# Values projected feature-major, the mask added on VectorE, and a new order of the attention steps, in a fused FFN-attention-FFN layer

### What is the reference?

```python
def ffn(x, W_r, W_k, W_v, mu_r, mu_k):            # x (4, 4096, 1024), float32, weights 1024x1024
    x_prev = concat([zeros, x[:, :-1]], axis=1)
    xr = mu_r * x + (1 - mu_r) * x_prev
    xk = mu_k * x + (1 - mu_k) * x_prev
    return sigmoid(xr @ W_r) * (square(relu(xk @ W_k)) @ W_v)

def attn(x):                                       # 16 heads of 64
    q, k, v = (x @ Wq.T + bq) / 8, x @ Wk.T + bk, x @ Wv.T + bv
    scores = q @ k.T + mask    # a row sees its chunk of 10 and 25 tokens back
    return softmax(scores) @ v @ Wo.T + bo

x = x + 0.5 * ffn(layernorm(x))
x = x + attn(layernorm(x))
x = x + 0.5 * ffn(layernorm(x))
```

### What does the change do?

- Values are projected as weights times activations, feature-major, into VT (high and low), per supertile in three parts: tokens of the first half (8 groups of 24 matmuls), and the two quarters after it (4 groups each, with two output chunks, 48 matmuls). For each attention unit TensorE transposes the window's 4 chunks, high and low, and VectorE copies them into one of three small value buffers (vtr). GpSimd carries the last 28 tokens of VT over to the next supertile, where before it carried the normalised activations.
- The mask is added on VectorE, from PSUM into the float32 score buffer, as a step of its own (score), ahead of the maximum (smax); the exponentials run in place in that buffer. The low part of the probabilities (slo) is a step of its own too.
- The sums over the eight chunks in the layer norm are adds of halves instead of strided reductions.
- Four staging buffers for weights instead of two, a stage each up to four quarters ahead, and the splits placed earlier.
- The order in attention: scores of the next unit ahead of the normalisation of this one, three places for fillers, and the second half of the next unit's exponentials behind pv. In the first supertile queries and values come ahead of the first scores.
- The value bias goes through wo as one more column of its first products, not as 192 one-column matmuls.

```diff
+def vt_tokens(s, part):
+
+    if part == 0:
+        return span(s, "at", 0)
+    return (400 * s + 200, 400 * s + 300) if part == 1 else (400 * s + 300, span(s, "at", 1)[1])
+
+
+def vt_chunks(part, g):
+
+    return [g] if part == 0 else [2 * g, 2 * g + 1]
+
+
+def vt_part(b):
+
+    return max(0, min(b - 4 * supertile(b) - 1, 2))
...
     for i, (b, u) in enumerate(units):
-        k = len(fill[i]) // 2
-        one, two = fill[i][:k], fill[i][k:]
-        nxt = units[i + 1] if i + 1 < len(units) else None
-        out.append(("soft", b, u))
-        if nxt:
-            out.append(("score",) + nxt)
-        if (b - 4 * s, u) == (3, 0):
-            one, two = one[:1] + ln3[1:3] + one[1:], two[:1] + ln3[3:4] + two[1:]
-        if (b - 4 * s, u) == (3, 1):
-            one = ln3[6:7] + one
-        out += one + [("tr", b, u)]
-        if nxt:
-            out.append(("exp",) + nxt + (0,))
-        out += two[:len(two) // 2]
-        if nxt:
-            out.append(("exp",) + nxt + (1,))
-        out += two[len(two) // 2:] + [("pv", b, u)]
-        if (b - 4 * s, u) == (2, 1):
-            out += [("cmask", 0)] * (s == 0) + ln3[:1]
-        if (b - 4 * s, u) == (3, 0):
-            out += ln3[4:6]
+        one, two, three = fill[i]
+        after = (lambda *steps: list(steps)) if i + 1 < len(units) else (lambda *steps: [])
+        nxt = units[(i + 1) % len(units)]
+        out += after(("score",) + nxt) + [("soft", b, u)] + one[:1] + [("slo", b, u)] + one[1:]
+        out += after(("smax",) + nxt) + two + [("vtr", b, u), ("tr", b, u)]
+        out += after(("exp",) + nxt + (0,)) + three + [("pv", b, u)] + after(("exp",) + nxt + (1,))
     return out + lay(ln3[7:], groups_of("wo", s, 1), range(NCH))
 
 
+def fillers(s, q, v0, v1, v2, wo, ln3):
+
+
+    b = 4 * s
+    first = [("score", b, 0)] + softmax(b, 0)
+    last = [[wo[2:4], wo[4:6], wo[6:] + ln3[:1]],
+            [v2[:1] + ln3[1:2], v2[1:2], ln3[2:3]],
+            [ln3[3:4] + v2[2:3], v2[3:] + ln3[4:6], ln3[6:7]]]
+    if s == 0:
+        fill = [[v1[:1], v1[1:2], []], [v1[2:3], [], []], [[], v1[3:], []], [[], [], []], [[], wo[:1], wo[1:2]]]
+        return q + v0 + first + [("cast", 0)], fill + last
+    fill = [[v0[6:7], v0[7:], q[:2]], [q[2:3], q[3:4], q[4:5]], [q[5:6], q[6:7], q[7:]],
+            [v1[:1], v1[1:2], v1[2:3]], [v1[3:], wo[:1], wo[1:2]]]
+    return v0[:4] + first + v0[4:6], fill + last
...
+FIRST = [0, 1, 3, 5, 7, 9, 11]
...
-    out = [("x", 0, 0), ("stage", 0), ("stage", 1)]
+    out = [("x", 0, 0)] + [("stage", n) for n in range(4)] + [("x", 0, 1)]
     ln = ln_chain(0, "f1", 0)
-    out += ln[:3] + [("consts", 0)] + ln[3:4] + [("split", 0), ("stage", 2)] + ln[4:7]
-    out += ln[7:14] + [("split", 1), ("stage", 3), ("x", 0, 1)] + ln[14:]
+    out += ln[:3] + [("consts", 0)] + ln[3:4] + [("split", 0), ("stage", 4)] + ln[4:]
     for s in range(NST):
         first = groups_of("r", s, "f1", 0)
         if s == 0:
             first += groups_of("k", s, "f1", 0)
-            for k, at in enumerate((1, 4, 7, 11, 15, 19)):
-                first[at:at] = [("split", 2 + k), ("stage", 4 + k)]
+            for k, at in enumerate(FIRST):
+                first[at + 2 * k:at + 2 * k] = [("split", 1 + k), ("stage", 5 + k)]
...
+FASTER = 20
+
+
+def staged_after(n):
+
+    return [n + 4] if n + 4 < STAGED else []
...
-        at = max(place[last[n - SLOTS]], at + PACE) if n < STAGED else place[last[n - SLOTS]]
+        at = max(place[last[n - SLOTS]], at + (PACE if n < FASTER else 2)) if n < STAGED else place[last[n - SLOTS]]
...
+    VT = [at(region[1], 2 * NCH * VW * i, "VT%d" % i, [128, NCH * VW], BF16) for i in range(2)]
+    Vb = [at(region[0], 2048 * j, "V%d" % j, [128, 1024], BF16) for j in range(3)]
...
+    am = [at(late, 10624 + 4 * NCH * QW[0] * i, "am%d" % i, [128, 2 * NCH * QW[i]], BF16) for i in range(2)]
+    stg = [at(late, 8192 * i, "stg%d" % i, [128, 2048], F32) for i in range(3)]
+    stg += [at(X[2], 0, "stg3", [128, 2048], F32)]
...
+            elif kind == "vt":
+                _, s, part, g = st
+                lo, hi = vt_tokens(s, part)
+                a, m = tcol(s, "at", lo), hi - lo
+                t.wait_ge(ln_done, 2 * s + (1 if part == 0 else 2))
+                for k, dj in enumerate(vt_chunks(part, g)):
+                    last = products(st, bank[:, k * m:k * m + m], lambda ci: thi(ci, a, a + m),
+                                    lambda ci: tch(lo2, ci, a, a + m), dj=dj)
+                last.then_inc(vt_mm, 1)
+            elif kind == "vtr":
+                _, b, u = st
+                s, w0 = supertile(b), window(b)
+                part = vt_part(b)
+                t.wait_ge(vt_lo, n("vt", s, part, (4 if part == 0 else 2) * (u + 1) - 1))
+                t.wait_ge(vrestored, s)
+                for reg in range(2):
+                    for c in range(4):
+                        last = eng.transpose(bank.ap().bitcast(BF16)[:, 512 * reg + 128 * c:512 * reg + 128 * c + 128],
+                                             vtch(reg, 4 * u + c, s, w0, w0 + 128), idt)
+                last.then_inc(vtr_mm, 1)
...
-                t.wait_ge(expd, 2 * (NTH[st] - 1))
-                m0 = 128 + 512 * (0 if b == 0 else 2 if b == NBLKS - 1 else 1)
-                for par in range(2):
-                    eng.matmul(sc[0:nq, 512 * par:512 * par + 512], idt[:, 0:nq], masks[:, m0:m0 + 512],
-                               start=True, stop=False)
...
-                                              start=False, stop=(pp == 3 and i == 2), tile_position=(p0, 0))
+                                              start=(i == 0), stop=(i == 2), tile_position=(p0, 0))
...
+                if s == h == 0:
+                    m += 1
+                    t.wait_ge(bv_cast, 2)
...
-                a_.wait_ge(trl_mm, n("score", b, u) - 2)
-                if s:
-                    a_.wait_ge(y_out[(2 * s + 2) % 3], 16 * ((2 * s - 1) // 3 + 1))
                 for e in range(4 * par, 4 * par + 4):
-                    last = eng.activation(out=sb[0:nq, 128 * e:128 * e + 128], in_=sc[0:nq, 128 * e:128 * e + 128],
+                    last = eng.activation(out=sb[0:nq, 128 * e:128 * e + 128], in_=sb[0:nq, 128 * e:128 * e + 128],
...
-                eng.tensor_reduce(out=sumb[NTH[st] % 2][:, 0:m],
-                                  in_=xv(s, h, a, a + m).rearrange("p c t -> p t c"),
-                                  axis=AX.X, op=ALU.add).then_inc(summed, 1)
+                pair = xpair.ap()[:, 0:2 * XW].rearrange("p (c t) -> p c t", c=2)[:, :, 0:m]
+                x3 = xv(s, h, a, a + m)
+                v.wait_ge(summed, NTH[st] - 1)
+                eng.tensor_tensor(out=pair, in0=x3[:, 0:2], in1=x3[:, 2:4], op=ALU.add).then_inc(sum_part, 1)
+                for i in (1, 2):
+                    v.wait_ge(sum_part, 3 * NTH[st] - 3 + i)
+                    eng.tensor_tensor(out=pair, in0=pair, in1=x3[:, 2 + 2 * i:4 + 2 * i], op=ALU.add).then_inc(sum_part, 1)
+                v.wait_ge(sum_part, 3 * NTH[st])
+                eng.tensor_tensor(out=sumb[NTH[st] % 2][:, 0:m], in0=xpair[:, 0:m], in1=xpair[:, XW:XW + m],
+                                  op=ALU.add).then_inc(summed, 1)
...
-                eng.tensor_reduce(out=sqsb[NTH[st] % 2][:, 0:m], in_=c3(square[h], 0, m).rearrange("p c t -> p t c"),
-                                  axis=AX.X, op=ALU.add).then_inc(sqsummed, 1)
+                for i, half in enumerate((4, 2)):
+                    v.wait_ge(sq_part, 2 * NTH[st] - 2 + i)
+                    eng.tensor_tensor(out=square3(h, 0, half, m), in0=square3(h, 0, half, m),
+                                      in1=square3(h, half, 2 * half, m), op=ALU.add).then_inc(sq_part, 1)
+                v.wait_ge(sq_part, 2 * NTH[st])
+                eng.tensor_tensor(out=sqsb[NTH[st] % 2][:, 0:m], in0=square3(h, 0, 1, m)[:, 0], in1=square3(h, 1, 2, m)[:, 0],
+                                  op=ALU.add).then_inc(sqsummed, 1)
...
+            elif kind == "vtr":
+                _, b, u = st
+                v.wait_ge(vtr_mm, NTH[st])
+                v.wait_ge(pv_mm, NTH[st] - 3)
+                v.wait_ge(v_mm, n("v", supertile(b), "f1", 0, NCH - 1))
+                eng.tensor_copy(out=Vb[unit(b, u) % 3][:, :],
+                                in_=dense[BANK[st]].ap().bitcast(BF16)).then_inc(vtr_ev, 1)
...
             elif kind == "score":
                 _, b, u = st
-                nq = queries(b)[1]
-                mx = smx[unit(b, u) % 2]
-                scv = sc.ap()[0:nq, :].rearrange("p (e t) -> p e t", e=8)
+                s, nq, sb = supertile(b), queries(b)[1], s32of(b, u)
+                m0 = 128 + 128 * (0 if b == 0 else 2 if b == NBLKS - 1 else 1)
                 v.wait_ge(score_mm, NTH[st])
+                v.wait_ge(trl_mm, NTH[st] - 2)
+                v.wait_ge(probs_lo2, NTH[st] - 2)
+                if s == 0:
+                    v.wait_ge(split_lo, STAGED)
+                else:
```

(144 more changed lines are left out.)

125 lines of the change are left out of this document (55 added, 70 removed).

### What does the profiler show before the change?

The page is one execution under the profiler, slowest core; times in us unless marked ns, Lnnn a source line. Parts: engine busy times, 40 slices in busy tenths (PEclk is TensorE's granted clock), DMA queues, the critical chain, the costliest instruction groups (busy, mean ns, idle before and its releaser), DMA issues.

```text
span 2126.3 us, 56416 instructions; the slowest of 8 cores (2119.7 to 2126.3 us)
## 1 busy us (share of the span) xinstructions
PE 1968.9 (93%) x22380; PEld 1851.0 (87%) x22380; DVE 1052.3 (49%) x1570; ACT 767.0 (36%) x2119; POOL 391.0 (18%) x580
## 2 busy tenths in 40 slices
PE   2798988999999989999998999999899999998898
PEld 1788967999999879999987999998789998987797
DVE  5656446637343464635346554444553735245531
ACT  3543343434323333432243434224333422243331
POOL 2311011223100122221011323101122321011130
PEclk9999988999999999999999999999999999999999
DMA  3667651334333042624222363422133524220421
GB/s 111 208 199 239 200 197 41 136 118 168 123 117 135 26 175 81 206 81 160 81 81 100 105 196 102 161 92 107 60 116 115 176 84 155 81 81 2 159 80 36
DMA packets 53999, 260.05 MB, mean 122 GB/s; under 512 B 4000, under 2 KB 24496, under 8 KB 24560
## 3 DMA queue, kind: packets, MB, share of 16 engines
q1 hardware_dynamic: 49600, 226.64, 32.6%
q0 software_dynamic: 4144, 29.82, 3.5%
HBM read 218.68 MB, written 37.76 MB: 121 GB/s over the span
## 4 chain that ended last, share of the span: by engine, by line
PE 76%; DVE 9%; issue 5%; ACT 5%; DMA 2%; POOL 2%; DVEq 0%; ACTq 0%; POOLq 0%; SPq 0%
PE dense L510 60%; PE dense L579 10%; DVE sqsb L851 2%; DVE sumb L826 2%; PE sc L604 1%; PE dense L639 1%; DVE T L842 1%; ACT w L679 1%; POOL plo L1036 1%; PE sc L596 1%; DMA stg<-wfk 1%; PE trl L624 1%; ACT sq L692 1%; DVE dmx L881 1%; DVE xmx L884 1%
## 5 line engine op out<-in xcount | busy, mean ns | idle before, releaser
L510 PE MATMUL dense<-xrh,w 128*128 128x200 bf16 (+2 forms) x5120 | 701.6, 253 | 39.0 <-POOL xrl L1000 26.1
L510 PE MATMUL dense<-xrl,w 128*128 128x200 bf16 (+2 forms) x2560 | 646.7, 253 | 0.0
L510 PEld LDWEIGHTS dense<-xrh,w 128*128 128x128 bf16 x5120 | 476.4, 98 | 57.1 <-issue 50.2
L510 PE MATMUL dense<-T,w 128*128 128x200 bf16 (+3 forms) x2560 | 356.1, 254 | 0.0
L510 PE MATMUL dense<-xkh,w 128*128 128x200 bf16 (+2 forms) x2560 | 349.8, 253 | 5.2 <-ACT T L723 4.4
L510 PE MATMUL dense<-xkl,w 128*128 128x200 bf16 (+2 forms) x1280 | 323.3, 253 | 0.0
L510 PE MATMUL dense<-lo,w 128*128 128x200 bf16 (+3 forms) x1280 | 320.9, 251 | 0.0
L510 PEld LDWEIGHTS dense<-xrl,w 128*128 128x128 bf16 x2560 | 251.0, 98 | 4.3
L510 PEld LDWEIGHTS dense<-xkh,w 128*128 128x128 bf16 x2560 | 238.3, 98 | 9.3 <-issue 5.9
L579 PE MATMUL dense<-w,T 128*128 128x256 bf16 x1344 | 242.9, 287 | 0.0
L510 PEld LDWEIGHTS dense<-T,w 128*128 128x128 bf16 x2560 | 235.3, 96 | 5.1
(11 more groups left out here) (96 smaller groups left out, 2407.8 us busy)
## 6 DMA issues: line engine op xcount, KB each, us to landing
w<-sc_wfr SPq DMA_DIRECT2D x36, 1024.0 KB, 5.4
w<-sc_wfk SPq DMA_DIRECT2D x36, 1024.0 KB, 5.8
w<-sc_wfv SPq DMA_DIRECT2D x36, 1024.0 KB, 5.4
w<-sc_wak SPq DMA_DIRECT2D x16, 1024.0 KB, 5.5
w<-sc_wq SPq DMA_DIRECT2D x16, 1024.0 KB, 5.5
w<-sc_wav SPq DMA_DIRECT2D x16, 1024.0 KB, 5.5
w<-sc_wo SPq DMA_DIRECT2D x16, 1024.0 KB, 5.7
y<-X SPq DMA_DIRECT2D x9, 800.0 KB, 6.9
```

The lines of the kernel that those rows point to most:

```text
L510: last = eng.matmul(out_ap, weight(step, 0, reg, ci, d0, 128), rhs, start=(ci == 0 and j == 0), stop=(ci == NCH - 1 and j == 2))
```

### How long did it take before?

| | |
|---|---|
| median of 3 timed runs | 2257.2 us (2150.32 to 2323.56) |
| the profiled execution | 2128.18 us |
| its span, slowest of 8 cores | 2126.3 us |
| PE busy | 1968.9 us, 93% |
| weight loads (PEld) busy | 1851.0 us, 87% |
| VectorE busy | 1052.3 us, 49% |
| ScalarE busy | 767.0 us, 36% |
| GpSimd busy | 391.0 us, 18% |
| granted TensorE clock, mean of the core | 0.974 |
| HBM traffic over the span | 121 GB/s |
| chain that ended last, by engine | PE 76%, DVE 9%, issue 5%, ACT 5%, DMA 2%, POOL 2% |

### What was predicted before the run?

TensorE was taken to bound the kernel, 93% busy in the second supertile's attention. 2128 - 62 - 20 - 10 + 25 = 2061 us, put at 2070 us because timed executions lay above the profiled one; range 2010 to 2160 us.

### Did it help?

Change in run time: -3.0%.

| | before | after |
|---|---|---|
| timed runs, median | 2203.76 us (4 runs, 2131.16 to 2323.56) | 2105.23 us (4 runs, 2068.43 to 2282.88) |
| the profiled execution | 2128.18 us | 2069.9 us |
| its span | 2126.3 us | 2068.5 us |
| PE busy | 1968.9 us | 1912.1 us |
| VectorE busy | 1052.3 us | 1066.4 us |

The changed kernel takes 0.9703 of the time before, 95% interval 0.966 to 0.9746: 3.0% faster. In some executions of either kernel the cores of one die had a lower clock and took longer; they stand in the medians and not in the ratio.

A forecast was written before the change was run, and what follows sets the result against it.

The forecast's parts named there:

- The base of the time: Whole kernel: sum from the profiled 2128 us gave 2061 us, raised to 2070 us because timed executions lay higher.
- TensorE's work, 62 us less: TensorE: value columns save 58 us, mask matmuls 23 us, new transposes of values cost 19 us; net 62 us less.
- Half-width matmuls: Value projection on TensorE: should keep the rate, since eight 100-column transposes took 0.35 us, 44 ns each.
- Value columns: Value projection on TensorE: 84 groups at 2.73 us, 229 us, become 399,000 columns, 171 us; 58 us saved.
- Mask: Attention units on TensorE: the mask matmuls go, 42 times 0.56 us, 23 us less.
- Transposes: Attention units on TensorE: new transposes of values, 42 times eight of 128 columns, about 0.45 us each time, 19 us more.
- Staging, 20 us less: Around 150 to 200 us: four buffers and earlier splits give back about 20 us of TensorE gaps and lowered clock.
- The adds, 10 us less: Layer norm: reductions of 3.08 us become adds of about 2 us; TensorE waits only sometimes, so 10 us less.
- Attention, 25 us back: Last units of each supertile: softmax loop shows, with added VectorE work and TensorE's unit down to about 9 us; plus 25 us.
- The strongest way to the other side: Attention: pv's copy ahead of second-half exponentials makes the loop 12 us a unit, 126 us more instead of 25; about 2165 us.

### Why was the prediction right or wrong?

The changed kernel is 3.0% faster (ratio 0.9703, 0.966 to 0.9746), and the main cause is that TensorE streams fewer columns: its busy time fell by 56.8 us (54.3 of them in the five attention stages) and the span by 57.8 us, with its idle time at 157.4 and 156.4 us. With the columns that the new projection of values saves put back as idle work, the kernel took 2112.4 us instead of 2068.5; with the mask's columns put back it took 2085.5 us. The idle time stayed only as a balance: 12.5 us less in the start, 15.9 us more in attention, 4.4 us less in the rest.

- **The base of the time.** The prediction took its sum from the profiled execution before (2128 us), which gave 2061 us, then said "timed executions before lay higher than the profiled one, so I say 2070 us". This is the step that failed: 9 us were added where the median given for the kernel before, 2257.2 us, lay 129 us above its profiled execution. So 2070 us beside that median reads as a change of 8%, where 3.0% came; the sum itself was a change of 3.1%. The new median, 2105.23 us, lay 35 us above its own profiled execution and in the range of 2010 to 2160 us; beside it stands 2203.76 us as the median of the four timed runs of the kernel before. That the profiled execution took 2069.9 us, just the 2070 us that were named, is luck: the 9 us were added for something else, and the terms of the sum miss in both directions, as follows.
- **TensorE's work, 62 us less.** The mechanism held: 21 windows of 128 tokens were projected for 2,078 different tokens, and now each token is projected once. Half-width matmuls keep the rate per column, as forecast from the transposes (48 of 100 columns in 2.15 us where 24 of 200 took 2.11 us). The Trainium skill, "TensorE: Matmul & The Clock Gate", section "Wait — 56ns, not 53.3ns?", gives a warm start-to-start time of N / 2.4 GHz plus about 2.5 ns. The estimate by that rule is 85.8 ns for 200 columns and 44.2 ns for 100; the traces agree, with 85.8 ns (24 in 2.06 us, before the change) and 44.8 ns (48 in 2.15 us). The sizes were high. Value columns: 58 us forecast. It priced every group of 24 matmuls of 256 columns at 2.73 us, while two groups in a row take 5.25 us in the same stage (columns: start us, us, what):

```profile
1085.57 5.25 PE dense L579 x48
```

At that row's price 84 groups would be 220 us and the saving 49 us, so an estimate from both rows is 49 to 58 us. With 115,000 of the 117,000 saved columns put back, the kernel took 44 us longer: TensorE was busy 49.0 us longer and idle 5.1 us less. Mask: 23 us forecast, 17 us measured. Its two matmuls took the full 0.56 us of their row in a unit without a wait (9.75 us instead of 9.19), but less where TensorE waits in the unit anyway (9.62 instead of 9.18). Transposes: 19 us forecast; eight take 0.45 us in the second supertile's full units, as forecast, and 0.72 us in one of its last (at 726.12 us). No run left them out.
- **Put at nothing: the value bias.** The change also drops 192 one-column matmuls for the value bias. In the trace before they hold TensorE from 297.94 to 305.42 us, 5.3 us of matmuls and a wait of 2.2 us between them. They were not tried alone.
- **Staging, 20 us less.** Right in size: with two buffers and the splits where they were the kernel took 2090.7 us, 22 us more. Of it 9.2 us lie in the first attention stage, while the prediction read its gaps from 150 to 200 us, in the start.
- **The adds, 10 us less.** Right in kind, a little small: with the reductions back 2082.8 us, 14 us more. The Trainium skill, "VectorE: DVE Perf Modes", section "Rules for kernel authors", says to expect 1× of `tensor_reduce` on a hot path and to consider restructuring; here 3,078 ns became 2,095 ns in three adds.
- **Attention, 25 us back.** The prediction had the softmax loop show in the last units of each supertile. The direction was right, the size high and the place wrong: TensorE's idle time in the five attention stages grew from 61.5 to 77.4 us, 15.9 us, most of it in the first supertile (19.5 to 29.3) and the last (12.9 to 17.9), and by only 1.1 us in the three between them. That the units of the first and last have too little to fill them was not tried. The prediction also gave nothing for the clock: in the last supertile's attention it fell from 0.97 to 0.92, which on 107.2 us of busy time is 5 to 6 us, an estimate from these figures.
- **The strongest way to the other side was wrong in sign.** It took the second half of the exponentials behind pv for a danger that could cost 126 us, with 12 us a unit. Units in the second supertile's attention take 9.2 us. With that half put back ahead of pv the kernel took 2083.4 us, 15 us more. What the prediction overlooked is that VectorE works in order: its subtraction for pv's result stands ahead of the mask add and the normalisation, so a late copy of pv delays the whole softmax (in such a unit the copy started 2.03 us after pv's first product instead of 0.85, and TensorE's waits for the low part were 27.2 us in all instead of 12.2). It also passed over what makes the order possible: the mask add moves the scores out of PSUM, and the next scores may start. With scores made to wait for the exponentials the kernel took 2163.5 us, 95 us more and slower than before the change.

The parts do not add up to the whole: 44 + 17 - 19 for columns, 22 for staging, 14 for adds and 5 for the bias, less 16 of new idle time in attention, is 67 us against 57.8. The 19 and the 5 are worked out from rows and not measured by a run, the effects were measured one at a time on top of the others, and what makes the difference stays open.

### What carries over to other kernels?

Where TensorE is over 90% busy, count columns: a layout that stops projecting a window's overlap twice paid here even though it added transposes, at nine tenths of the columns' price. A VectorE pass that looks like pure cost may pay by emptying a PSUM bank a step earlier, so ask of each pass what it lets start; here the early release was worth 95 us together with the new order, and its worth in the old order was not tried. When steps of several engines are put in order, the place of a copy on one engine is also a place in the queue of the next engine that reads it.

### What did the hardware show that was not expected?

- Waiting costs more than its length. With the scores waiting for the exponentials, TensorE's idle time grew by 71.3 us (156.4 to 227.7) and the span by 95.0 us. The other 23.7 us are busy time for the same matmuls (1912.1 to 1935.8): the mean granted clock fell from 0.972 to 0.96, and in the second supertile's attention it was 0.93 instead of 0.95:

```profile
659.50:780.50 121.00, 97.42 (x1528) 92.87 (x1525) 69.19 (x108) 46.08 (x171) 10.50 (x8) 0.93 0.22 79
```

- Two halves of one subtraction hold each other up, and the one that starts first wins. VectorE's half of the low part of the probabilities took 692 ns before and takes 966 ns on average after, while GpSimd's half went from 1,527 to 1,362 ns:

```profile
L1001 DVE TENSOR_TENSOR plo<-s 100x512 bf16<-100x512 f32 x38 | 36.7, 966 | 0.3
```

That mean mixes two cases. Before, VectorE's half started first in all 42 units and took 0.68 or 0.69 us. After, it takes that in 27 of 42 units and 1.02 to 1.54 us in the other 15; in each of those GpSimd's half had started first and was still running, and took 1.03 or 1.04 us. At 679.77 us GpSimd starts and takes 1.04 us, VectorE starts 0.05 us later and takes 1.54; at 688.94 us VectorE starts and takes 0.68 us, GpSimd starts 0.02 us later and takes 1.57. No run changed the order of the two alone.
